# First attention of an eight-stage kernel: one values block per step, maxima paired across heads, masks on VectorE, operands through DRAM

## The chip, the cores and the metric

The kernel runs on one core of a Trainium2 chip. The time is that of the device for one execution, in microseconds (us). The change is judged by the median of such runs. Engines are named as the profile names them: PE (TensorE; PEld are its weight loads), DVE (VectorE), ACT (ScalarE), POOL (GpSimd), SP (SyncE, which issues the DMAs here). PSUM has eight banks of 128 x 512 floats. PE writes them; DVE and ACT read them.

## The reference

Four residual blocks over x of 2048 x 128: an attention with rotary positions (16 heads of 8), a tree feed-forward, an attention with a low-rank key and value projection (16 heads of 64), and the feed-forward again. Only the first is touched:

```python
qkv = layernorm(x) @ Wqkv + bqkv                 # x: 2048 x 128
q, k = rope(q), rope(k)                          # 16 heads of 8
scores = jnp.einsum('bhqd,bhkd->bhqk', q, k) * 8 ** (-0.5)
scores = jnp.where(causal, scores, -jnp.inf)
weights = jax.nn.softmax(scores, axis=-1)
x = x + einsum('bhqk,bhkd->bhqd', weights, v) @ Wproj + bproj
```

The softmax's maximum is taken for every query over all of its keys, so the scores are computed twice: once with queries on the partitions, for the maxima, and once with keys on the partitions, for the exponentials.

## The kernel before

`AttentionA` handles the heads in four groups `gr` of four, and the queries in four chunks `j` of 512. The sixteen pairs (j, gr) are its items c. An item has 4 (j + 1) steps, one for each tile `kt` of 128 keys, 160 steps n in all. A step has two half steps, h = 2n + p, one for each pair p of the group's heads (heads 2p and 2p + 1).

**Operands.** `vector_project`, `scalar_project` and `gpsimd` make, per chunk c, rotated queries and keys in two parts, a rounded one (`hi`, ACT, L602) and the rest (`lo`, POOL, L582), in `a_part[c % 2]`. The tiles `a_q[gr]` and `a_k[gr]` (128 x 2048) hold for each head a strip of 32 partitions: three slots of 8 rows, hi, lo, hi of the queries against hi, hi, lo of the keys, and in row 24 the negated maximum against a row of ones. `sync_load` fills them with copies of 8 partitions each, one for each head, slot and operand: 96 per chunk (L552). The parts of chunk c + 2 wait for the copies of chunk c (L578, L600). After the copies of chunk c it issues, in `sync_rows`, the negated maxima of chunk c - 1's items (L564), four copies an item, each item when DVE has its row ready. The queue is in order. POOL first fills all of `a_k` with ones (L572).

**Maxima.** `plan` spreads jobs over the half steps by hand. A job ("max", c, t, ch, p) is one piece of up to 512 keys for 128 queries and one pair: two matmuls (L729) into two of the three banks in `m` (`SLOTS` = 3), and two reduces on DVE (L655). A piece at the diagonal (a corner, 128 of the 320 jobs) also gets eight small matmuls that add the mask (L737), four for each head. PE may write a bank when DVE has reduced what was in it: before a job it waits until all but one of the earlier pieces are done. Ten jobs and the first row come before the first step (`early`); the others are spread so that item c's row is ready three steps ahead of its first scores; 310 jobs fall on half steps 0 to 253, none later. A "row" job turns the negated maxima of an item (L745) and DVE writes them to `mrow` (L668). A "turn" job turns an item's finished output (L751, DVE L675 and L678).

**A half step** on PE, in this order: the scores of pair p for step n (two matmuls into two of the banks `s`, L765; for an item's first they wait for its row), the jobs that `plan` put there, and the values of pair p for step n - 2 (`values`, L780; two matmuls of 9 columns into 32-partition strips of bank `pv`, each two instructions in the trace). ACT makes the exponentials of the two heads at once (L612) into `a_p`, POOL clears the masked corner in diagonal steps (L590). When an item's last values are done, DVE copies `pv` to `ot` (L689), and the next item's first values wait for that.

What a half step is, in the code (`tensor`, from L792):

```python
for h, jobs in enumerate(self.at):
    n, p = divmod(h, 2)
    if n < self.NS:
        self.scores(nc, pe, n, p)
    for job in jobs:
        self.tensor_job(nc, pe, job)
    if 0 <= n - self.LAG < self.NS:
        self.values(nc, pe, n - self.LAG, p)
```

## Time and profile before

| | us |
|---|---|
| median of 3 runs | 2308.2 (2307.72 to 2308.43) |
| the profiled execution | 2289.48 |
| its span, first to last instruction | 2287.8 |
| PE busy | 2004.2 (88%), 10428 matmuls |
| DVE busy | 1390.5 (61%) |
| ACT busy | 1289.9 (56%) |
| POOL busy | 772.0 (34%) |
| mean granted clock of PE | 0.858 |

Busy times are those of the profiled execution. The clock is a share of full speed: 1.00 is 2.4 GHz, 0.50 is 1.2 GHz. Matmuls are pipelined and the ends of their bars are modelled, so a matmul's start tells more than its end: the start of the next block tells how long PE was held.

### The profile page before, as it was taken

To read this page: it belongs to the slowest core of one execution; us is meant where nothing else is said; L and a number is where in the kernel's file an instruction comes from. 1 tells how busy PE (TensorE), PEld (TensorE's weight loads), DVE (VectorE), ACT (ScalarE), POOL (GpSimd) and SP (SyncE) were. 2 spreads that over 40 slices of the span, in tenths; PEclk is the share of its full clock that TensorE was granted. 3 is DMA by queue.
4 is the path that set the end of the run, shared out by engine and by line. 5 is a ranking of instruction groups with operands and counts; after the bars stand their busy time and mean duration, and the time that the engine had idled before them with its cause. 6 is when DMAs were issued, how large, how long until landed. Compare 5 with 4: busy or idle time off the path is not lost. (4 is left out here: it accounts for less than half of the span.)

```text
span 2287.8 us, 34607 instructions
## 1 busy us (share of the span) xinstructions
PE 2004.2 (88%) x10428; PEld 1138.2 (50%) x10428; DVE 1390.5 (61%) x2567; ACT 1289.9 (56%) x2325; POOL 772.0 (34%) x709
## 2 busy tenths in 40 slices
PE   4118899999999996976999999999999999998798
PEld 2113323222222223754666666666666666666675
DVE  4215566665755206666677777777777776773665
ACT  1001233443543473753788777877777887875176
POOL 2001100000000002760455455555555554554176
PEclk8555577876966796996999999999999999999899
DMA  3110101000000000000000000000000000002200
GB/s 123 25 19 9 21 1 25 4 1 1 1 1 1 1 1 9 1 0 5 8 13 13 10 12 10 10 12 11 11 10 12 10 12 10 10 10 67 92 1 18
DMA packets 51526, 34.96 MB, mean 15 GB/s; under 512 B 38993, under 2 KB 44881, under 8 KB 50897
## 3 DMA queue, kind: packets, MB, share of 16 engines
q1 hardware_dynamic: 51408, 33.62, 5.5%
q8 instruction: 46, 0.75, 0.1%
q14 instruction: 72, 0.58, 0.1%
HBM read 17.48 MB, written 9.44 MB: 12 GB/s over the span
## 5 line engine op out<-in xcount | busy, mean ns | idle before, releaser
L208 POOL TENSOR_TENSOR lo<-pb,hi 128x512 fp32r<-128x512 f32 (+3 forms) x432 | 522.1, 1222 | 558.1 <-ACT hi L199 557.9
L612 ACT ACTIVATE a_p<-banks 128x1024 f32<-128x1024 f32 (+3 forms) x320 | 286.1, 896 | 417.8 <-PE banks L765 417.4
L655 DVE TENSOR_REDUCE a_mpart<-banks 128x1 f32<-128x512 f32 (+3 forms) x640 | 360.8, 606 | 262.1 <-PE banks L737 141.1
L409 PE MATMUL banks<-hi,b_v 128*66 128x512 f32 (+3 forms) x1280 | 461.7, 368 | 0.8 <-POOL lo L208 0.6
L306 ACT ACTIVATE pb<-banks 128x512 f32<-128x512 f32 (+3 forms) x640 | 341.2, 533 | 214.4 <-PE banks L343 101.3
L243 DVE TENSOR_REDUCE mpart<-banks 128x1 f32<-128x512 f32 (+3 forms) x640 | 373.8, 605 | 138.1 <-PE banks L360 98.7
L343 PE MATMUL banks<-b_q,b_k 128*128 128x512 f32 (+7 forms) x1280 | 373.9, 373 | 13.1 <-ACT pb L306 8.1
L780 PE MATMUL banks<-a_p,a_v 128*9 128x512 f32 (+3 forms) x1280 | 370.4, 667 | 5.6 <-DVE a_ot L689 5.6
L199 ACT ACTIVATE hi<-pb 128x512 fp32r<-128x512 f32 (+3 forms) x640 | 358.1, 560 | 0.0
L590 POOL TENSOR_SCALAR_AFFINE_SELECT a_p<-a_p 128x256 f32<-128x256 f32 x128 | 52.3, 408 | 651.3 <-ACT a_p L612 651.3
L343 PEld LDWEIGHTS banks<-b_q,b_k 128*128 128x128 f32 (+1 forms) x1280 | 226.4, 190 | 77.9 <-ACT pb L306 19.2
L729 PE MATMUL banks<-a_k,a_q 24*128 24x512 f32 (+3 forms) x640 | 179.2, 557 | 95.7 <-DVE a_v L640 59.9
L765 PEld LDWEIGHTS banks<-a_q,a_k 25*128 25x128 f32 x640 | 71.1, 219 | 363.9 <-issue 225.5
L360 PE MATMUL banks<-b_k,b_q 128*128 128x512 f32 (+3 forms) x640 | 232.4, 399 | 18.1 <-DVE mpart L243 16.6
L208 DVE TENSOR_TENSOR lo<-pb,hi 128x512 fp32r<-128x512 f32 (+2 forms) x208 | 191.3, 920 | 66.6 <-ACT hi L199 65.2
L409 PE MATMUL banks<-lo,b_v 128*66 128x512 f32 (+3 forms) x640 | 230.2, 360 | 0.0
L765 PE MATMUL banks<-a_q,a_k 25*128 25x512 f32 (+3 forms) x640 | 181.2, 563 | 50.7 <-DMA a_q<-a_mrow 50.6
L409 PEld LDWEIGHTS banks<-hi,b_v 128*66 128x66 f32 x1280 | 178.5, 140 | 57.9 <-issue 1.9
L1304 POOL TENSOR_TENSOR lo<-f_msk,hi 128x512 fp32r<-128x512 f32 x128 | 161.9, 1288 | 76.5 <-ACT hi L1278 76.5
L360 PEld LDWEIGHTS banks<-b_k,b_q 128*128 128x128 f32 x640 | 121.2, 195 | 61.3 <-DVE mpart L243 41.4
L729 PEld LDWEIGHTS banks<-a_k,a_q 24*128 24x128 f32 x640 | 78.2, 242 | 123.5 <-DVE a_v L640 60.1
L1270 ACT ACTIVATE f_act<-banks,bin 128x512 f32<-128x512 f32 x128 | 86.5, 689 | 48.0 <-PE banks L1226 43.8
(119 smaller groups left out, 2306.6 us busy)
## 6 DMA issues: line engine op xcount, KB each, us to landing
att_b<-b_att SPq DMA_DIRECT2D x64, 128.0 KB, 2.0
pb<-att_b SPq DMA_DIRECT2D x16, 512.0 KB, 3.3
a_q<-a_part SPq DMA_DIRECT2D x192, 16.0 KB
a_k<-a_part SPq DMA_DIRECT2D x192, 16.0 KB
b_wh<-in_w_heads SPq DMA_DIRECT2D x17, 128.0 KB, 2.1
a_tables<-in_cos SPq DMA_DIRECT2D x1, 1024.0 KB, 5.6
a_tables<-in_sin SPq DMA_DIRECT2D x1, 1024.0 KB, 7.7
win<-in_win SPq DMA_DIRECT2D x1, 1024.0 KB, 9.1
```

The lines of the kernel that those rows point to most:

```text
L199: nc.scalar.activation(g.hi[:, n % NB, off:C], g.pb[:, n % NB, off:C], ACT.Copy)\
L208: where.tensor_tensor(g.lo[:, n % NB, off:C], g.pb[:, n % NB, off:C], g.hi[:, n % NB, off:C].bitcast(F32), ALU.subtract)\
L243: nc.vector.tensor_reduce(g.mpart[:, i, ch:ch + 1], self.sm[m % 2][:, 0:w], axis=AX.X, op=ALU.max).then_inc(self.mx_done, 1)
L306: nc.scalar.activation(g.pb[:, n % NB, off:C], self.st[n % 2][:, off:C], ACT.Exp, scale=self.D ** -0.5).then_inc(self.exp_done, 1)
L343: mm = nc.tensor.matmul(out[:, off:C], k[:, kt * P:(kt + 1) * P], q[:, j * C + off:(j + 1) * C], start=i == 0, stop=i == len(pairs) - 1 an ...
L360: mm = nc.tensor.matmul(out[:, 0:w], self.q_max[1 - b][:, i * P:(i + 1) * P], self.k_max[1 - b][:, ch * C:ch * C + w], start=True, stop=no ...
L409: mm = nc.tensor.matmul(self.pv[j % 2][0:v.shape[1], off:C], v, e, start=kt == 0 and i == 0, stop=n == LAST_UNIT[j] and i == len(prods) - ...
L612: nc.scalar.activation(self.p[:, n % self.NBUF, 2 * p:2 * p + 2, off:C], self.s[:, 2 * p:2 * p + 2, off:C], ACT.Exp, scale=DA ** -0.5)\
L655: nc.vector.tensor_reduce(self.mpart[:, c % 2, 2 * p + i, t, ch:ch + 1], self.m[(m + i) % self.SLOTS][:, 0:w], axis=AX.X, op=ALU.max)\
L729: mm = nc.tensor.matmul(self.m[(m + i) % self.SLOTS][:, 0:w], self.q[gr][rows, q0:q0 + P], self.k[gr][rows, ch * C:ch * C + w], start=True ...
L765: mm = nc.tensor.matmul(self.s[:, i, off:C], self.k[gr][rows, kt * P:(kt + 1) * P], self.q[gr][rows, j * C + off:(j + 1) * C], start=True, ...
L780: mm = nc.tensor.matmul(self.pv[32 * i:32 * i + DA + 1, off:C], self.v[:, kt, gr * self.HG + i, 0:DA + 1], self.p[:, n % self.NBUF, i, off ...
```

## The change

Five things, all in the first attention:

- `sync_load` writes each part of a chunk whole (128 partitions) to a DRAM tensor `stacks` (operand, head, 32 rows, 2048), three copies an operand, waits for them, and loads each group's 128 x 512 block of `a_q` and `a_k` with one copy, eight a chunk. Rows 24 to 31 of `stacks` are filled with ones from DRAM at the start, on SP, behind the tables and before the later weights; POOL's fill goes. The parts of chunk c + 2 wait for the three copies of each operand of chunk c.
- `plan` swaps the two pairs of a piece wherever the first would be of the same pair as the half step's scores. The turns come a half step earlier.
- The mask matmuls go. For a corner DVE adds a mask of 128 x 512 (`mask_wide`) and takes the maximum in one instruction, whose output goes back to the bank.
- `values` runs once per step, in its first half step, for all four heads, and waits for both pairs' exponentials.
- The copy of `pv` to `ot` goes from DVE to ACT (`take`), between the two exponentials of the step in whose first half step the item's last values are issued.

```diff
--- before.py
+++ after.py
@@ -449,13 +449,13 @@
...
-    STAGED = 16 * 2 * 3 * HG
...
+        self.stacks = g.stacks
...
-        self.rcp = sb("a_rcp", [P, TPC, self.HG], F32)
+        self.rcp = sb("a_rcp", [P, 2, TPC, self.HG], F32)
...
+        self.v_ones = sem(f"{name}_v_ones")
...
-        self.staged = [[sem(f"{name}_staged{i}_{gr}") for gr in range(self.G)] for i in range(2)]
+        self.spilled = [sem(f"{name}_spilled{i}") for i in range(2)]
+        self.staged = [[sem(f"{name}_staged{c}_{gr}") for gr in range(self.G)] for c in range(NC)]
...
@@ -518,12 +520,20 @@
...
+                job, other = todo[done], todo[done + 1] if done + 1 < len(todo) else todo[done]
+                if job[0] == "max" and job[4] == h % 2 and other[:4] == job[:4]:
+                    todo[done], todo[done + 1] = other, job
                 self.at[h].append(todo[done])
...
+        self.first_max = [min(todo.index(("max", c, 0, 0, p)) for p in range(2)) for c in range(len(self.ITEMS))]
+        self.first_max = [todo[at] for at in self.first_max]
+        self.last_max = [max(todo.index(("max", c, TPC - 1, j, p)) for p in range(2))
+                         for c, (j, gr) in enumerate(self.ITEMS)]
+        self.last_max = [todo[at] for at in self.last_max]
         for c, n in enumerate(self.LAST):
-            self.at[2 * (n + self.LAG) + 3].insert(0, ("turn", c))
+            self.at[2 * (n + self.LAG) + 2].insert(0, ("turn", c))
...
@@ -540,18 +550,22 @@
 
     def sync_load(self, sp):
 
-        sp.wait_ge(self.filled, 1)
+        sp.wait_ge(self.filled, 32)
         for c in range(NC):
-            for which, (dst, order) in enumerate(((self.q, self.Q_PARTS), (self.k, self.K_PARTS))):
+            cols = slice(c * C, (c + 1) * C)
+            for which, order in enumerate((self.Q_PARTS, self.K_PARTS)):
                 sp.wait_ge(self.hi_done, 2 * c + which + 1)
                 sp.wait_ge(self.lo_done, 2 * c + which + 1)
+                for slot, part in enumerate(order):
+                    sp.dma_start(self.stacks[which, :, slot * DA:(slot + 1) * DA, cols],
+                                 self.part[c % 2][:, which, part, :].bitcast(F32))\
+                        .then_inc(self.spilled[which], 16)
+            for which, dst in enumerate((self.q, self.k)):
+                sp.wait_ge(self.spilled[which], 48 * (c + 1))
                 for gr in range(self.G):
-                    for slot, part in enumerate(order):
-                        for i in range(self.HG):
-                            row, src = 32 * i + slot * DA, 32 * gr + i * DA
-                            sp.dma_start(dst[gr][row:row + DA, c * C:(c + 1) * C].bitcast(F32),
-                                         self.part[c % 2][src:src + DA, which, part, :].bitcast(F32))\
-                                .then_inc(self.staged[c % 2][gr], 16)
+                    sp.dma_start(dst[gr][:, cols].bitcast(F32),
+                                 self.stacks[which, gr * self.HG:(gr + 1) * self.HG, :, cols])\
+                        .then_inc(self.staged[c][gr], 16)
             if c >= 1:
                 self.sync_rows(sp, c - 1)
...
@@ -568,16 +582,13 @@
...
     def gpsimd(self, nc, pool):
-        for gr in range(self.G):
-            ins = nc.gpsimd.memset(self.k[gr][:, :].bitcast(F32), 1.0)
-        ins.then_inc(self.filled, 1)
-        nc.gpsimd.memset(self.v[:, :, :, DA:], 1.0).then_inc(self.filled, 1)
+        nc.gpsimd.memset(self.v[:, :, :, DA:], 1.0).then_inc(self.v_ones, 1)
...
             if c >= 2 and which == 0:
-                for gr in range(self.G):
-                    pool.wait_ge(self.staged[c % 2][gr], self.STAGED * (c // 2))
+                for spilled in self.spilled:
+                    pool.wait_ge(spilled, 48 * (c - 1))
...
@@ -597,8 +608,8 @@
...
             if c >= 2 and which == 0:
-                for gr in range(self.G):
-                    act.wait_ge(self.staged[c % 2][gr], self.STAGED * (c // 2))
+                for spilled in self.spilled:
+                    act.wait_ge(spilled, 48 * (c - 1))
...
@@ -606,12 +617,21 @@
         for n in range(self.NS):
             off = self.offset(n)
             for p in range(2):
+                if p == 1 and n - self.LAG in self.LAST:
+                    self.take(nc, act, self.LAST.index(n - self.LAG))
                 act.wait_ge(self.st_ready, 2 * n + p + 1)
                 if n >= self.NBUF:
-                    act.wait_ge(self.pv_done, 2 * (n - self.NBUF) + p + 1)
+                    act.wait_ge(self.pv_done, n - self.NBUF + 1)
                 nc.scalar.activation(self.p[:, n % self.NBUF, 2 * p:2 * p + 2, off:C],
                                      self.s[:, 2 * p:2 * p + 2, off:C], ACT.Exp, scale=DA ** -0.5)\
                     .then_inc(self.exp_done, 1)
+        self.take(nc, act, len(self.LAST) - 1)
+
+    def take(self, nc, act, c):
+        act.wait_ge(self.pv_done, self.LAST[c] + 1)
+        if c >= 2:
+            act.wait_ge(self.m_ready, self.index["turn", c - 2] + 1)
+        nc.scalar.activation(self.ot[:, c % 2, :], self.pv, ACT.Copy).then_inc(self.ot_taken, 1)
 
 
     def vector_project(self, nc, dve):
@@ -647,15 +667,19 @@
...
-            w = self.width(c, t, ch)
-            if c >= 2 and t == 0 and ch == 0 and p == 0:
+            w, corner = self.width(c, t, ch), ch == self.ITEMS[c][0]
+            if c >= 2 and job == self.first_max[c]:
                 dve.wait_ge(self.negm_ready, c - 1)
             for i in range(2):
                 dve.wait_ge(self.m_ready, m + i + 1)
-                nc.vector.tensor_reduce(self.mpart[:, c % 2, 2 * p + i, t, ch:ch + 1],
-                                        self.m[(m + i) % self.SLOTS][:, 0:w], axis=AX.X, op=ALU.max)\
-                    .then_inc(self.m_done, 1)
-            if t == TPC - 1 and ch == self.ITEMS[c][0] and p == 1:
+                top = self.mpart[:, c % 2, 2 * p + i, t, ch:ch + 1]
+                piece = self.m[(m + i) % self.SLOTS][:, 0:w]
+                if corner:
+                    nc.vector.tensor_tensor_reduce(piece, piece, self.g.mask_wide[:, C - w:C], 1.0, LOWEST,
+                                                   ALU.add, ALU.max, top).then_inc(self.m_done, 1)
+                else:
+                    nc.vector.tensor_reduce(top, piece, axis=AX.X, op=ALU.max).then_inc(self.m_done, 1)
+            if job == self.last_max[c]:
...
@@ -672,21 +696,19 @@
...
-            nc.vector.reciprocal(self.rcp[:, :, :], out[:, :, :, DA]).then_inc(self.rcp_done, 1)
+            if c >= 2:
+                dve.wait_ge(self.m_done, self.index["turn", c - 2] + 1)
+            nc.vector.reciprocal(self.rcp[:, c % 2, :, :], out[:, :, :, DA]).then_inc(self.rcp_done, 1)
...
     def vector(self, nc, dve):
         for job in self.early:
             self.vector_job(nc, dve, job)
-        for h, jobs in enumerate(self.at):
-            for c, n in enumerate(self.LAST):
-                if h == 2 * (n + self.LAG) + 2:
-                    dve.wait_ge(self.pv_done, 2 * n + 2)
-                    nc.vector.tensor_copy(self.ot[:, c % 2, :], self.pv).then_inc(self.ot_taken, 1)
+        for jobs in self.at:
             for job in jobs:
                 self.vector_job(nc, dve, job)
 
@@ -720,25 +742,14 @@
...
-            if t == 0 and ch == 0 and p == 0:
-                pe.wait_ge(self.staged[j % 2][gr], self.STAGED * (j // 2 + 1))
-            w = self.width(c, t, ch)
-            q0, corner = (TPC * j + t) * P, ch == j
+            if job == self.first_max[c]:
+                pe.wait_ge(self.staged[j][gr], 32)
+            w, q0 = self.width(c, t, ch), (TPC * j + t) * P
             for i in range(2):
                 rows = slice(32 * (2 * p + i), 32 * (2 * p + i) + self.KM)
-                mm = nc.tensor.matmul(self.m[(m + i) % self.SLOTS][:, 0:w], self.q[gr][rows, q0:q0 + P],
-                                      self.k[gr][rows, ch * C:ch * C + w], start=True, stop=not corner)
-                if not corner:
-                    mm.then_inc(self.m_ready, 1)
-            if corner:
-                for r in range(4):
-                    for i in range(2):
-                        rows = slice(32 * (2 * p + i), 32 * (2 * p + i) + 32)
-                        mm = nc.tensor.matmul(self.m[(m + i) % self.SLOTS][:, w - P:w],
-                                              g.mask_rows[rows, 0, r, :], g.mask_rows[rows, 1, r, :],
-                                              start=False, stop=r == 3)
-                        if r == 3:
-                            mm.then_inc(self.m_ready, 1)
+                nc.tensor.matmul(self.m[(m + i) % self.SLOTS][:, 0:w], self.q[gr][rows, q0:q0 + P],
+                                 self.k[gr][rows, ch * C:ch * C + w], start=True, stop=True)\
+                    .then_inc(self.m_ready, 1)
...
@@ -766,17 +777,17 @@
...
-    def values(self, nc, pe, n, p):
+    def values(self, nc, pe, n):
         c, kt = self.STEPS[n]
         j, gr = self.ITEMS[c]
         off = self.offset(n)
         if n in self.DIAGONAL:
-            pe.wait_ge(self.mask_done, 2 * self.DIAGONAL.index(n) + p + 1)
+            pe.wait_ge(self.mask_done, 2 * self.DIAGONAL.index(n) + 2)
         else:
-            pe.wait_ge(self.exp_done, 2 * n + p + 1)
-        if kt == 0 and p == 0 and c >= 1:
+            pe.wait_ge(self.exp_done, 2 * n + 2)
+        if kt == 0 and c >= 1:
             pe.wait_ge(self.ot_taken, c)
-        for i in (2 * p, 2 * p + 1):
+        for i in range(self.HG):
             mm = nc.tensor.matmul(self.pv[32 * i:32 * i + DA + 1, off:C],
                                   self.v[:, kt, gr * self.HG + i, 0:DA + 1],
                                   self.p[:, n % self.NBUF, i, off:C], start=kt == 0,
@@ -785,7 +796,7 @@
...
-        pe.wait_ge(self.filled, 2)
+        pe.wait_ge(self.v_ones, 1)
...
@@ -795,8 +806,8 @@
                 self.scores(nc, pe, n, p)
             for job in jobs:
                 self.tensor_job(nc, pe, job)
-            if 0 <= n - self.LAG < self.NS:
-                self.values(nc, pe, n - self.LAG, p)
+            if p == 0 and 0 <= n - self.LAG < self.NS:
+                self.values(nc, pe, n - self.LAG)
...
-        mask_rows = sb("mask_rows", [P, 2, TPC, P], BF16)
+        mask_wide = sb("mask_wide", [P, C], F32)
...
+        g.stacks = nc.dram_tensor("qk_stacks", (2, H, 32, T), F32, kind="Internal").ap()
...
+                for which in range(2):
+                    sp.dma_start(att.stacks[which, :, att.KM:, :], t["ones"]).then_inc(att.filled, 16)
...
-    mask_rows = np.zeros((TPC, P // TPC, 2, TPC, P), np.float32)
-    for r in range(TPC):
-        mask_rows[:, :, 0, r] = np.eye(P, dtype=np.float32)[32 * r:32 * r + 32]
-        mask_rows[:, :, 1, r] = masks[32 * r:32 * r + 32, 1]
-    mask_rows = mask_rows.reshape(P, 2, TPC, P)
...
+        "mask_wide": np.concatenate([np.zeros((P, C - P), np.float32), masks[:, 1]], axis=1),
+        "ones": np.ones((H, 32 - 3 * DA, T), np.float32),
```

## Rows read from the trace of the kernel before

**Rows 1.** Stretches of the span: length; busy us (instructions) by engine; PE clock, DMA share, GB/s.

```profile
0.00:100.06 100.06, 24.20 (x81) 13.05 (x82) 29.24 (x79) 7.56 (x12) 15.29 (x15) 0.71 0.28 81
...
100.06:159.75 59.69, 10.83 (x101) 6.73 (x102) 8.45 (x22) 2.12 (x3) 1.43 (x2) 0.50 0.13 24
...
159.75:776.90 617.15, 574.60 (x3138) 178.93 (x3138) 371.51 (x686) 225.86 (x255) 45.96 (x111) 0.68 0.03 6
...
776.90:865.00 88.10, 87.23 (x423) 20.65 (x421) 3.72 (x11) 60.52 (x66) 7.36 (x19) 1.00 0.00 1
...
865.00:2287.80 1422.80, 1307.33 (x6688) 918.84 (x6688) 977.62 (x1771) 993.82 (x1990) 701.94 (x564) 0.95 0.05 15
```

**Rows 2.** PE's waits up to 880 us: who waited, for whom; total, times, longest.

```profile
PE banks L729 <- DVE a_v L640: 59.9, 1, 59.9
...
PE banks L765 <- DMA a_q<-a_mrow: 50.6, 2, 43.8
```

**Rows 3.** SP's queue (start, us, instruction), and a DMA issue (KB, us to landing).

```profile
26.93 32.20 SPq L552 DMA_DIRECT2D a_q<-a_part  x48
...
156.21 52.30 SPq L564 DMA_DIRECT2D a_q<-a_mrow  x16
...
a_tables<-in_sin SPq DMA_DIRECT2D x1, 1024.0 KB, 7.7
```

**Rows 4.** Timeline: half steps, scores and maxima of the same pair, full clock, then lower.

```profile
603.28 0.50 PE L765 MATMUL banks<-a_q,a_k 25*128 25x512 f32 x2
...
603.95 1.03 PE L780 MATMUL banks<-a_p,a_v 128*9 128x512 f32 x4
...
604.91 0.50 PE L765 MATMUL banks<-a_q,a_k 25*128 25x512 f32 x2
...
732.19 0.79 PE L765 MATMUL banks<-a_q,a_k 25*128 25x512 f32 x2
...
735.15 0.79 PE L765 MATMUL banks<-a_q,a_k 25*128 25x512 f32 x2
```

**Rows 5.** Timeline: half steps, scores and maxima of different pairs, first at the lower clock.

```profile
668.25 0.79 PE L765 MATMUL banks<-a_q,a_k 25*128 25x512 f32 x2
...
668.25 0.79 PE L729 MATMUL banks<-a_k,a_q 24*128 24x512 f32 x2
...
668.97 1.88 PE L780 MATMUL banks<-a_p,a_v 128*9 128x512 f32 x4
...
670.78 0.49 PE L765 MATMUL banks<-a_q,a_k 25*128 25x512 f32 x2
...
671.35 6.88 DVE L655 TENSOR_REDUCE a_mpart<-banks 128x1 f32<-128x512 f32 x10 [0.95 <-PE banks L729]
...
672.18 0.49 PE L765 MATMUL banks<-a_q,a_k 25*128 25x512 f32 x2
```

**Rows 6.** Stretches, as in rows 1: first items, a same-pair run, an other-pair run.

```profile
175.00:290.00 115.00, 98.19 (x566) 37.55 (x566) 59.63 (x122) 24.79 (x34) 11.83 (x29) 0.50 0.08 15
...
709.00:725.00 16.00, 16.00 (x46) 3.17 (x44) 7.35 (x12) 6.01 (x6) 0.00 (x0) 0.50 0.00 1
...
670.70:677.70 7.00, 7.00 (x42) 1.48 (x40) 5.91 (x10) 4.89 (x5) 0.00 (x0) 1.00 0.01 2
```

**Rows 7.** Timeline of 0.15 and 0.15 us: the matmuls of one values block.

```profile
791.12 0.60 PE L780 MATMUL banks<-a_p,a_v 128*9 128x512 f32 x2
...
791.55 0.60 PE L780 MATMUL banks<-a_p,a_v 128*9 128x512 f32 x2
```

**Rows 8.** Timeline: reduces back to back, and the matmul that waited for a bank.

```profile
693.20 2.56 DVE L655 TENSOR_REDUCE a_mpart<-banks 128x1 f32<-128x512 f32 x4
...
693.93 0.50 PE L729 MATMUL banks<-a_k,a_q 24*128 24x512 f32 x2
```

**Rows 9.** Timeline: two exponentials back to back.

```profile
697.32 2.09 ACT L612 ACTIVATE a_p<-banks 128x1024 f32<-128x1024 f32 x2 [0.86 <-PE banks L765]
```

**Rows 10.** Groups by line: a two-operand DVE instruction that reads a bank.

```profile
L629 DVE SCALAR_TENSOR_TENSOR a_tmp<-banks,ba,a_tables 128x512 f32<-128x512 f32 x16 | 11.2, 741 | 62.3 <-POOL a_part L582 57.4 <-PE banks L702 4.9
```

7 lines of the change are left out of this document (3 added, 4 removed).

## The prediction

> **What bounds the kernel now.** I read the busy time of each engine by stage first. Five stretches cover the whole span [rows 1]: 0 to 100.06 us and 100.06 to 159.75 us, in which TensorE (PE) is busy 24.2 and 10.8 us only; 159.75 to 776.90, the steps of first attention that carry maxima (PE busy 574.6 of 617.2 us, VectorE (DVE) 371.5, ScalarE (ACT) 225.9, mean granted clock 0.68); 776.90 to 865.00, the steps after the last maximum (PE 87.2 of 88.1 us); and everything behind 865.0, which the change leaves alone. So four fifths of the change's ground is bound by PE, and the first 160 us by something that is no engine.
>
> The waits name it. PE stands 59.9 us for the last values of `vector_project` (L640) and 43.8 us for a row that DMA brings into `a_q` [rows 2]. Both are SyncE's (SP's) queue: 48 small copies take it 32.2 us, 0.67 us each, four such groups stand between 26.93 and 156.16 us, and only then come the row copies at 156.21 [rows 3].
>
> Inside the steps, the timeline of PE shows what a half step (one pair of heads) costs. Where scores and maxima belong to the same pair they follow each other: a half step is 1.63 us at the full clock, of which the values take 0.96 (603.95 to 604.91), and 2.96 us at the lower level [rows 4]. Where they belong to different pairs, both start at the same moment, and the half step is 2.53 us at the lower level and 1.40 at the full one [rows 5]. Worked through, the plan has, of the 254 half steps with maxima, 96 that begin with the same pair and 158 with the other. The clock goes with it in part: a same-pair run stands at 0.50 for 16 us [rows 6], though another runs at the full level (matmuls of 0.50 instead of 0.79 us) [rows 4]; an other-pair run begun at the lower level is at the full one a half step later [rows 5] and stays at 1.00; the first items, narrow and full of masks, stay at 0.50 for 115 us [rows 6]. The two levels are 1.2 and 2.4 GHz.
>
> **The change, part by part.** I take the profiled execution: 2289.5 us, of which the span is 2287.8; the median of the runs shown is 2308.2, 18.7 us more, and I carry a difference of the profile over to the median unchanged.
>
> *Staging.* Removed: 384 copies of 0.67 us. Added per chunk: 6 spills and 8 loads of 256 KB. I give each the 0.67 us of a copy now, 9 us of issue; they move 3.67 MB, at 289 GB/s (81 at a share of 0.28 [rows 1]) about 13 us. Neither a spill nor a reload that depends on it is in the trace; a landing takes 7.7 us at most (a 1 MB table among many loads [rows 3]) and about 1 us at least (four row copies of 0.6 us issue are in after 3.5 [rows 2, 3]). I take 3 us. POOL loses four memsets, SP gains two fills of 1 MB, ahead of the later weights; they land while the projection runs. The path: chunk 0's q parts exist at 26.9 us, k parts at 29.4; spilled at 34, loaded at 40. ACT and POOL wait for the spills, no longer for copies into q and k, so chunks 2 and 3 are projected without the 57 us pause, and PE may start at 43. The early maxima and row 0 took 59.7 less the 43.8 of the wait, 16 us [rows 1, 2]; without their mask matmuls I give them 12, so row 0 is ready at 55; SP, which has issued chunk 1 by then, brings it in 3.5 us as at 156.21 to 159.75. First scores at **59 us**, not 159.75: 101 us less. Bounds 52 and 80. Queued behind SP's new waits are the rows of chunk j and the next chunk; chunk 2 starts when row 3 is out (half step 11) and is done some 15 us later, before row 4 (half step 23).
>
> *Maxima against the other pair, and values once per step.* In every half step scores and maxima now start together, 0.44 us (1.40 less 0.96) instead of 0.67 at the full clock [rows 4, 5]. The values of two heads are two matmuls that start together at 791.12 and two more at 791.55 [rows 7]: heads in different column strips overlap completely. I take four heads at the same 0.96 us. PE then needs 0.44 + 0.96 + 0.44 = 1.84 us a step instead of 2.8 to 5.9. It stops being the bound, and the next limit is **the loop between DVE and PE over three banks**. From the trace: a reduce every 0.64 us (2.56 for four), the next pair's matmul 0.09 us behind the first reduce (693.20 + 0.64 + 0.09 = 693.93) [rows 8], and DVE starts 0.57 us behind the matmul (670.78 to 671.35) [rows 5]. With t = 0 at the reduce of the odd half: matmuls of the even half at 0.73, its reduce at 1.30, values 1.17 to 2.13, matmuls of the odd half at 2.13, its reduce at 2.70. So 2.70 us a step, 1.35 a half step, against an average of 617.15 / 254 = 2.43 now. ACT's two exponentials, 2.09 us [rows 9], fit in.
>
> *The sum for the steps with maxima.* DVE's busy time there is 371.5 us. Less 14 copies of `ot` that go to ACT, each taken as a reduce of 512 columns (9), plus the masking. That operation is not in the trace: 256 of the 640 reduces become a two-operand instruction; the nearest rows are the plain reduce, 0.64 us apart [rows 8], and a two-operand one out of a bank, 741 ns [rows 10]. I take the difference, 0.1 us, for the first of each of 128 pairs (the second runs while PE answers), 13 us; the bounds are 0 and 0.3 us on all 256 (77 us). That makes 375. Overhead of the loop: a full pair's 1.35 less its two reduces of 0.64 is 0.07, x 217 = 15; for the narrow pairs, which wait for PE longer than they reduce, I estimate 0.17 x 90 = 15; 14 turns at 0.8 (four transposes that DVE waits for) 11, 15 rows at 0.3, 5. Sum 421. The 1024 mask matmuls leave PE and pay nothing beyond this, since PE is not the bound. Clock: at the lower level the same chain gives 0.64 + 0.09 + 0.72 + 1.81 + 0.87 = 4.13 us a step (0.72 from 668.25 to 668.97, values 1.81 = 2.53 less that, 0.87 = 0.57 and the 0.30 that a matmul is longer) [rows 5], 0.71 more per half step. I grant the 32 first half steps (wide maxima few, 22 us) and two half steps behind each of 12 turns (17 us): 39. So **460 us** instead of 617.2. Bounds: 370 (DVE without a gap) and 560 (two thirds of it at the lower level).
>
> *ACT's new wait.* ACT takes `ot` between the exponentials of one step, and waits for the values that PE issued in that step's first half. Behind it stands one exponential, and for that the next scores of its pair. PE's values of the next item come a half step later than before and 1.3 us or more behind, while I estimate the copy at 0.7 us, DVE's own time for it on the timeline; the stall of PE for `ot` (5.6 us in all) goes. With ACT not the bound I cost it at nothing while maxima run; in the last 33 steps, where ACT is the bound, twice 0.7 us.
>
> *The last steps.* 24 full steps at 2.12 us (ACT) = 51, 8 diagonal ones at an estimated 1.55 = 12.4, two copies and the drain 4: **68 us** instead of 88.1. Row 15 is issued three steps ahead of its scores, 4.4 to 6.3 us, and needs about 5: at most 1 us lost.
>
> Sum: 59 + 460 + 68 = 587 us at the point that was 865.0, **278 us less**. Profile 2011.5, median **2030**.
>
> **Rivals.**
> *The clock stays low.* For it: now each turn is followed by a lower clock in most items, and under the new bound PE idles a third of a step; the first 115 us of steps ran wholly at 0.50 [rows 6]. Against it: the other-pair run rises at once [rows 5], and the last steps, which carry scores and values alone, hold 1.00 [rows 1]. Price: 0.71 x 222 less the 17 above = 141, plus 33 steps at 3.25 instead of 2.12 = 37: 2208 in full, 2120 for half of it. Chance 0.12. The Trainium skill, page "TensorE: Matmul & The Clock Gate", section "Why this matters for your kernels", says that idle gaps between bursts of matmuls send the clock back to its lower level, and by it this rival gains; whether gaps this short do so no row here shows.
>
> *Four heads overlap only two by two.* Then values take 1.82 us in one piece, PE stands in its order behind them, and the odd half's reduce comes at 3.55 instead of 2.70: 0.85 x 111 steps = 94, and the last steps at 2.68: 18. 2142, and the change has not done what it says. For it: the trace shows no more than two heads at once. Against it: four matmuls in four row strips (scores and maxima) do start together [rows 5]. Chance 0.12.
>
> *The reloads run on few DMA engines.* Now a copy of 8 partitions moves 24 GB/s at a share of 0.13 of sixteen engines, 11.5 GB/s for a busy one; the first 100 us show 81 at 0.28, 18 GB/s [rows 1]. If the reload, whose DRAM side is 4 heads x 32 rows, used four engines, it would take 3.6 to 5.7 us and a chunk's eight 29 to 46 instead of 8; the row copies stand behind chunk 1, so the start slips by 36 to 70 us, and row 4 behind chunk 2 by up to 15. 2066 to 2115. Against it: one stride serves all 128 rows. Chance 0.15. The skill's page "DMA: Bandwidth & Descriptors", in "Why a DMA increments its semaphore by 16 and not by 1", lets the slowest dimension of both sides set the number of engines; with that dimension taken as the 4 heads it is this rival.
>
> *Slower than before:* masking on DVE costs so much that DVE alone eats the gain. 278 us over 256 instructions is 1.1 us each: it decides from a mean of 1.7 us instead of 0.6. The nearest two-operand row is 0.74 us [rows 10]. 2308 and more; chance 0.01.
>
> *Better:* clock full throughout, narrow pairs without overhead: 460 becomes 405, 1975; chance 0.07.
>
> **How the numbers follow.** Forecast case 0.50 (2000 to 2065 by its own bounds), few engines 0.15, clock 0.12, two by two 0.12, better 0.07, slower 0.01, mixtures 0.03. The range from 1975 to 2145 holds the forecast, few engines, two by two and half of the clock case, and leaves out some 0.15. About 0.2% is what a measurement here can tell from no change. Faster 0.98, same 0.005, slower 0.015.
>
> **What would show it.** PE's long waits before 160 us gone and first scores near 59; SP with 14 copies a chunk; scores and maxima of every half step starting together; the eight matmuls of the values within 1.03 us; reduces of full steps every 1.35 us a pair and DVE busy over 80% of that stretch; a clock above 0.9 from the fifth item on; the masking instruction at 0.65 to 0.8 us for 512 columns; last steps at 2.1 us; the part behind unchanged at 1422.8 us. Most likely to be wrong: the clock, then the masking, then the reloads.

## The result

The changed kernel takes 2128.7 us (median of 4 runs, 2122.43 to 2130.05) where the kernel before takes 2308.3 beside it: a ratio of 0.921, 95% interval 0.918 to 0.924. It is 180 us faster; 278 were forecast, and the 2030 us predicted are 99 too few. The span of the profiled execution fell by 159.5 us (2287.8 to 2128.3), 118.5 less than forecast.

The stretches of the changed kernel, with the columns of [rows 1]. The second ends with the last maximum, the third with the last values. The clock of a stretch is a mean over time: a value between 0.50 and 1.00 is time at the lower level and time at the full one.

```profile
0.00:59.90 59.90, 30.59 (x102) 16.01 (x102) 39.14 (x121) 10.10 (x15) 10.85 (x13) 0.86 0.77 264
59.90:633.00 573.10, 487.12 (x2208) 146.50 (x2208) 380.14 (x910) 223.83 (x268) 44.58 (x111) 0.50 0.04 14
633.00:699.40 66.40, 62.37 (x415) 17.06 (x411) 1.60 (x6) 57.04 (x67) 6.81 (x17) 0.89 0.00 1
699.40:2128.30 1428.90, 1310.58 (x6688) 919.32 (x6688) 983.14 (x1770) 992.33 (x1991) 700.82 (x564) 0.95 0.05 15
```

| us | before | forecast | after |
|---|---|---|---|
| to the first scores | 159.75 | 59 | 59.9 |
| steps with maxima | 617.2 | 460 | 573.1 |
| last steps | 88.1 | 68 | 66.4 |
| all behind | 1422.8 | 1422.8 | 1428.9 |

Two of the three terms came out within 2 us. Nearly the whole miss (113.1 of 118.5) is in the steps with maxima, and the row says where to look: the granted clock is 0.50 over the 573 us, against 0.68 before, though DVE's busy time (380 us) is the one forecast. Two whole steps of PE's timeline there:

```profile
601.79 0.79 PE L776 MATMUL banks<-a_q,a_k 25*128 25x512 f32 x2
601.80 0.79 PE L750 MATMUL banks<-a_k,a_q 24*128 24x512 f32 x2
602.39 0.62 PE L776 MATMUL banks<-a_q,a_k 25*128 25x512 f32 x2
603.41 0.79 PE L750 MATMUL banks<-a_k,a_q 24*128 24x512 f32 x2 [0.39 <-DVE a_mpart L681]
604.13 1.90 PE L791 MATMUL banks<-a_p,a_v 128*9 128x512 f32 x8
605.96 0.79 PE L776 MATMUL banks<-a_q,a_k 25*128 25x512 f32 x2
605.96 0.79 PE L750 MATMUL banks<-a_k,a_q 24*128 24x512 f32 x2
606.56 0.62 PE L776 MATMUL banks<-a_q,a_k 25*128 25x512 f32 x2
607.57 0.80 PE L750 MATMUL banks<-a_k,a_q 24*128 24x512 f32 x2 [0.39 <-DVE a_mpart L681]
608.30 1.90 PE L791 MATMUL banks<-a_p,a_v 128*9 128x512 f32 x8
```

The order of the work is the one described: scores and maxima of the first half start together (601.79), those of the second wait 0.39 us for DVE, and the eight matmuls of all four heads' values are one block of 1.90 us. A step is 4.17 us (601.79 to 605.96 from scores to scores, 604.13 to 608.30 from values to values), where the prediction's chain gave 4.13 for the lower level and 2.70 for the full one. The chain was right; the level was not. But for 3.6 us from 357.25 on (matmuls of 0.50 instead of 0.79 us, behind 5 us without a gap; the fall at 360.83 follows two waits of 0.62 and 0.46 us), the clock comes up only when the maxima are over. Stretches of 10, 5 and 5 us around that point:

```profile
630.00:640.00 10.00, 9.52 (x54) 3.10 (x54) 2.61 (x9) 6.49 (x9) 1.17 (x3) 0.50 0.00 0
640.00:645.00 5.00, 5.00 (x32) 0.99 (x24) 0.00 (x0) 2.65 (x3) 0.00 (x0) 0.61 0.01 3
645.00:650.00 5.00, 4.58 (x30) 1.16 (x26) 0.00 (x0) 4.84 (x6) 0.00 (x0) 1.00 0.00 2
```

PE is busy throughout 640 to 645 and at the full level behind it, and stays there though it waits for ACT again. Its waits between 59.9 and 633 us, the first rows of that view:

```profile
PE banks L750 <- DVE a_mpart L678: 46.9, 87, 1.0
PE banks L750 <- DVE a_mpart L681: 38.3, 84, 0.7
PE banks L776 <- DMA a_q<-a_mrow: 4.2, 1, 4.2
```

Some 85 us of waits for DVE in 171 pieces of half a microsecond, none over 1.0. So three readings were open: the clock is low because of these gaps (G); it is low because of what the matmuls are (few rows of the array in use), whatever the gaps (L, later S); or the clock hardly matters and DVE, with its new masking instruction, is the bound (D).

### The profile page after: what moved, and what is told of

Same layout as the page of the kernel before. It is cut to its first block and busy times, and to the rows that moved or that the text cites. A ratio compares the mean times of both kernels' runs of the same rounds, so it can differ in the third digit from the quotient of the medians.

```text
span 2128.3 us, 32509 instructions
## 1 busy us (share of the span) xinstructions
PE 1890.7 (89%) x9404; PEld 1098.9 (52%) x9404; DVE 1404.0 (66%) x2807; ACT 1283.3 (60%) x2341; POOL 763.1 (36%) x705
## 5 line engine op out<-in xcount | busy, mean ns | idle before, releaser
L625 ACT ACTIVATE a_p<-banks 128x1024 f32<-128x1024 f32 (+3 forms) x320 | 272.4, 894 | 362.2 <-PE banks L776 360.9
L681 DVE TENSOR_REDUCE a_mpart<-banks 128x1 f32<-128x512 f32 x384 | 247.4, 686 | 124.2 <-PE banks L750 123.1
L750 PE MATMUL banks<-a_k,a_q 24*128 24x512 f32 (+3 forms) x640 | 232.5, 723 | 94.2 <-DVE a_mpart L678 52.7
L208 DVE TENSOR_TENSOR lo<-pb,hi 128x512 fp32r<-128x512 f32 (+2 forms) x208 | 197.3, 949 | 66.6 <-ACT hi L199 65.2
L791 PE MATMUL banks<-a_p,a_v 128*9 128x512 f32 (+3 forms) x1280 | 239.8, 838 | 0.3 <-POOL a_p L601 0.2
L776 PEld LDWEIGHTS banks<-a_q,a_k 25*128 25x128 f32 x640 | 80.2, 282 | 223.2 <-issue 176.1
L750 PEld LDWEIGHTS banks<-a_k,a_q 24*128 24x128 f32 x640 | 91.2, 282 | 194.4 <-DVE a_mpart L681 97.7
L678 DVE CUSTOM_DVE_ANT_0 banks<-banks,mask_wide 128x128 f32<-128x128 f32 (+3 forms) x256 | 121.3, 515 | 64.3 <-PE banks L750 63.5
```

What stands on the lines that cost most here:

```text
L208: where.tensor_tensor(g.lo[:, n % NB, off:C], g.pb[:, n % NB, off:C], g.hi[:, n % NB, off:C].bitcast(F32), ALU.subtract)\
L625: nc.scalar.activation(self.p[:, n % self.NBUF, 2 * p:2 * p + 2, off:C], self.s[:, 2 * p:2 * p + 2, off:C], ACT.Exp, scale=DA ** -0.5)\
L681: nc.vector.tensor_reduce(top, piece, axis=AX.X, op=ALU.max).then_inc(self.m_done, 1)
L750: nc.tensor.matmul(self.m[(m + i) % self.SLOTS][:, 0:w], self.q[gr][rows, q0:q0 + P], self.k[gr][rows, ch * C:ch * C + w], start=True, sto ...
L776: mm = nc.tensor.matmul(self.s[:, i, off:C], self.k[gr][rows, kt * P:(kt + 1) * P], self.q[gr][rows, j * C + off:(j + 1) * C], start=True, ...
L791: mm = nc.tensor.matmul(self.pv[32 * i:32 * i + DA + 1, off:C], self.v[:, kt, gr * self.HG + i, 0:DA + 1], self.p[:, n % self.NBUF, i, off ...
```

## The experiments

Each kernel is the changed one with an edit, of which the main lines are shown. The stretches of all of them, in us, from their profiled executions (granted clock in brackets), beside the medians of 4 or 5 runs; the first scores start between 57.6 and 61.5 us in each. The runs were made in four comparisons, each beside the kernel before, whose median was 2308.3, 2295.3, 2301.4 and 2302.6 us in them; a difference between medians of two comparisons has no interval of its own.

| kernel | with maxima | last steps | median |
|---|---|---|---|
| changed | 573.1 (0.50) | 66.4 | 2128.7 |
| values per pair | 475.0 (0.82) | 90.1 | 2053.3 |
| useless scores | 633.0 (0.50) | 67.1 | 2188.0 |
| masks on PE | 612.4 (0.51) | 68.3 | 2170.6 |
| staging alone | 599.6 (0.70) | 90.4 | 2193.6 |
| filler 128 x 128 | 639.7 (0.74) | 65.5 | 2215.3 |
| filler 128 x 9 | 615.7 (0.75) | 67.5 | 2180.8 |
| filler 24 x 128 | 701.5 (0.50) | 67.9 | 2258.9 |
| merged at the end | 476.2 (0.81) | 69.1 | 2033.8 |
| plan's order | 584.3 (0.50) | 67.7 | 2143.3 |
| per pair, plan's order | 560.6 (0.70) | 92.9 | 2126.7 |
| per pair, values ahead | 707.2 (0.66) | 93.1 | 2266.9 |
| merged at the end, masks on PE | 501.7 (0.82) | 72.2 | 2072.7 |

**Values per pair.** The values of each pair again in that pair's half step. The copy of the output on ACT moves half a step with them, to the next step's first half.

```diff
-            if p == 0 and 0 <= n - self.LAG < self.NS:
-                self.values(nc, pe, n - self.LAG)
+            if 0 <= n - self.LAG < self.NS:
+                self.values(nc, pe, n - self.LAG, p)
```

> The changed kernel with one part undone: the values of each pair of heads again in that pair's half step (two blocks of PE work a step instead of one); staging, order of the maxima and masking on DVE stay. In the changed kernel the steps with maxima (59.9 to 633 us) ran at a granted clock of 0.50, 4.17 us a full step, with PE busy 8.5 to 9.3 us of 10. Theory G (the clock is low because PE waits for DVE inside every step; PE without gaps would bring it up): here PE has more work, at the full level 2 x 1.40 = 2.8 us a full step, which is no less than the loop over DVE needs, so it has no gaps, the clock rises and the stretch takes 400 to 470 us instead of 573, in spite of the added work; the last steps go back from 66 to about 88: 1980 to 2060 in all. Rival L (the clock stays low whatever the gaps are, since the matmuls of maxima with 24 rows do it): a full step is 2 x 2.53 = 5.06 us, the stretch 640 us or more, 2200 to 2240 in all. Rival D (DVE with its accumulator reads is the bound, the clock hardly matters): the stretch stays at 573, the last steps add 22, 2150.

Measured: 2053.3 us (2049.79 to 2055.67), ratio to the kernel before 0.893 (0.889 to 0.897): undoing this part of the change makes it 75 us faster. PE's timeline, a full step and a half:

```profile
471.80 1.03 PE L791 MATMUL banks<-a_p,a_v 128*9 128x512 f32 x4
472.76 0.50 PE L776 MATMUL banks<-a_q,a_k 25*128 25x512 f32 x2
472.77 0.50 PE L750 MATMUL banks<-a_k,a_q 24*128 24x512 f32 x2
473.20 1.03 PE L791 MATMUL banks<-a_p,a_v 128*9 128x512 f32 x4
474.16 0.50 PE L776 MATMUL banks<-a_q,a_k 25*128 25x512 f32 x2
474.17 0.50 PE L750 MATMUL banks<-a_k,a_q 24*128 24x512 f32 x2
474.59 1.03 PE L791 MATMUL banks<-a_p,a_v 128*9 128x512 f32 x4
```

A half step is 1.40 us without a gap (471.80 to 473.20), at the full level; the stretch is

```profile
59.90:534.90 475.00, 434.58 (x2190) 116.48 (x2190) 375.96 (x905) 231.26 (x266) 44.28 (x109) 0.82 0.05 17
```

PE issues about the same instructions (2190) and DVE the same work (376 us), and the stretch is 98 us shorter. D falls: DVE isn't what makes 573 us of it. L falls as it was stated too. G's total (1980 to 2060) holds; the stretch, 475.0, is just above its 400 to 470. The 90.1 us behind are the other side: there the merged block is worth 24.

**Fillers.** If gaps are the cause, filling them must do what values per pair did. The first one:

```diff
             for job in jobs:
+                if fill and job[0] == "max":
+                    self.filler(nc, pe, n, p)
+                    fill = False
                 self.tensor_job(nc, pe, job)
```

> The changed kernel with useless matmuls added: ahead of the maxima of every half step, PE computes the scores of the other pair into their banks once too often (they are written again or come a half step early), where PE otherwise waits for DVE. Nothing else changes. Theory G (gaps of PE keep the clock low): PE's full step becomes 1.84 + 0.88 = 2.7 us at the full level, dense, the clock rises for most of the stretch and it takes 430 to 510 us instead of 573: 1990 to 2070 in all. Rival L (low whatever the gaps are): at the lower level the added matmuls are 1.6 us a full step and fill at most the 0.5 us of gap, so 4.17 becomes 5.2 to 5.4, the stretch 690 or more, 2230 to 2270. Rival D (DVE is the bound): the stretch stays at 573 as long as PE keeps up: 2130 to 2150.

Measured: 2188.0 us (2186.46 to 2190.88). PE is busy for 569.6 of 633.0 us and the clock does not move, as L had it; the time is 42 us below L's and above G's and D's. So filling is not enough, and the shape was varied next, in the same place and with 256 columns streamed in each (the diff is the matmul alone; K is 128, 128 or 24 rows, M 128, 9 or 128 columns):

```diff
+        nc.tensor.matmul(self.s[0:M, 2 * r, 0:256], g.wa[0:K, 4, 0:M], g.xnT[0:K, 0:256],
+                         start=True, stop=True)
```

> The changed kernel with one useless matmul ahead of the maxima of every half step, now of all 128 rows and 128 columns (256 elements long, f32, into a bank of the other pair's scores), about 0.85 us at the lower level: as long as the useless scores of the run before, whose 25 rows in two strips left the clock at 0.50 throughout (stretch with maxima 633 us, PE busy 0.90 of it). What is left of the theory of the gaps is a theory of shape, S: the clock counts PE's work only where it uses many rows of the array (the values with 128), and the values' share of the time in the changed kernel (1.9 of 4.17 us) is too small, while it is 3.6 of 5.06 with values per pair. By S the clock rises in most of the wide steps and the stretch takes 440 to 520 us instead of 573: 2000 to 2080 in all. By rival B (values per pair brought the clock up because the longest wait of PE became shorter or because the loop itself got tighter, whatever the rows) the clock stays at 0.50 and the stretch takes 630 to 660: 2185 to 2215.

> As the filler of 128 rows and 128 columns, in the same place and for the same length, but 9 columns wide, the shape of one head's values. If rows alone count (S), it raises the clock as the 128-column one does: 2000 to 2080. If the cells in use count (rows times columns), it stays near 0.50: 2185 to 2215, and the 128-column filler alone rises.

> As the filler of 128 rows and 128 columns, in the same place and for the same length, but of 24 rows in one strip. By S the clock stays at 0.50 and the stretch takes 630 to 660 us: 2185 to 2215, as with the useless scores. If it rises here too (2000 to 2080), rows have nothing to do with it and the useless scores failed for another reason (their two waits for ACT, 21 us).

Measured: 2215.3 us (2190.96 to 2263.97; the profiled one 2191.0, with a clock of 0.891 over the whole execution, the longest one 0.854), 2180.8 (2174.12 to 2182.32) and 2258.9 (2254.49 to 2261.68). The stretches with maxima, in this order, below the one with useless scores:

```profile
59.90:692.90 633.00, 569.57 (x2702) 207.22 (x2704) 378.88 (x906) 223.80 (x267) 44.04 (x109) 0.50 0.04 12
```

```profile
59.90:699.64 639.74, 605.77 (x2703) 232.25 (x2703) 376.95 (x906) 232.88 (x267) 44.85 (x110) 0.74 0.04 12
```

```profile
59.90:675.63 615.73, 578.33 (x2700) 162.67 (x2702) 376.11 (x906) 231.55 (x266) 44.17 (x110) 0.75 0.04 13
```

```profile
59.90:761.35 701.45, 662.05 (x2704) 285.86 (x2700) 378.89 (x906) 233.29 (x267) 44.93 (x110) 0.50 0.04 11
```

All four add some 495 matmul instructions in one place. With 128 rows the granted clock goes from 0.50 to 0.74 and 0.75; with 24 or 25 rows it stays at 0.50, even where PE has no gap at all. That is this stretch of the 24-row filler, 40 us:

```profile
700.00:740.00 40.00, 39.95 (x156) 16.54 (x156) 18.35 (x36) 14.88 (x16) 0.00 (x0) 0.50 0.00 0
```

So G as it stood falls, and among these four the clock goes with the rows. Three limits. By time alone the 128-row fillers look like rival B (2185 to 2215); it is the clock that speaks against it. Columns aren't shown not to matter: in the first 280 us of the stretch the clock is 0.54 with 128 columns and 0.65 with 9, the filler holds PE for 1.15 and 0.95 us at the lower level, and the runs of the first spread over 73 us. And the 24-row filler differs from the 128-row ones in how it overlaps too: it starts beside scores and maxima (all three at 701.90).

No filler pays for itself. The times expected of the 128-row ones (2000 to 2080) were 100 us or more too low, since a filler stands between scores and maxima, which then no longer start together; a full step at the full level is 3.73 us here (427.06 to 430.79), where the chain without a filler has 2.70:

```profile
427.06 0.51 PE L776 MATMUL banks<-a_q,a_k 25*128 25x512 f32 x2
427.51 0.60 PE L784 MATMUL banks<-xnT,wa 128*9 128x256 f32 x2
428.04 0.50 PE L750 MATMUL banks<-a_k,a_q 24*128 24x512 f32 x2
430.79 0.50 PE L776 MATMUL banks<-a_q,a_k 25*128 25x512 f32 x2
```

The time of the 24-row one, 2258.9, was also missed (2185 to 2215): its full step at the lower level is 5.31 us (701.90 to 707.21), 1.14 more than without it.

**Gaps with many rows.** The edit is against the kernel with values per pair.

```diff
+            ahead = p == 1 and n < self.NS and not any(job[0] == "turn" for job in self.at[h + 1])
+            if ahead and 0 <= n - self.LAG < self.NS:
+                self.values(nc, pe, n - self.LAG, p)
             for job in jobs:
                 self.tensor_job(nc, pe, job)
-            if 0 <= n - self.LAG < self.NS:
+            if not ahead and 0 <= n - self.LAG < self.NS:
                 self.values(nc, pe, n - self.LAG, p)
```

> The kernel with values per pair, but in the odd half steps the values come before the maxima instead of behind them: the same matmuls, in an order in which DVE has to wait longer between the maxima of the two halves and PE afterwards for DVE. It tells gaps from rows. A full step at the full level should be about 3.3 us with some 0.4 to 0.5 of gaps for PE, 14% of it: more than the 11% of the changed kernel (0.47 of 4.17 us). Theory S (the clock follows the share of time in which all 128 rows work): the values still take 1.93 of 3.3 us, so the clock stays at the full level in the wide steps: granted clock of the stretch 0.78 or more, the stretch 510 to 570 us, 2090 to 2150 in all. Theory G (gaps): the clock falls to 0.50 as in the changed kernel and a full step is 5.1 to 5.6 us: the stretch 640 or more, over 2210.

Measured: 2266.9 us (2263.09 to 2290.05), above what theory S gave; in the range of G's time, but with a granted clock of 0.66 that is neither's. PE's timeline at the full level, and behind it two stretches, one at the lower and one at the full level:

```profile
751.79 0.50 PE L750 MATMUL banks<-a_k,a_q 24*128 24x512 f32 x2 [0.48 <-DVE a_mpart L678]
752.22 1.03 PE L791 MATMUL banks<-a_p,a_v 128*9 128x512 f32 x4
753.18 0.50 PE L776 MATMUL banks<-a_q,a_k 25*128 25x512 f32 x2
753.61 1.03 PE L791 MATMUL banks<-a_p,a_v 128*9 128x512 f32 x4
754.58 0.50 PE L750 MATMUL banks<-a_k,a_q 24*128 24x512 f32 x2
754.91 0.40 PE L776 MATMUL banks<-a_q,a_k 25*128 25x512 f32 x2
755.86 0.50 PE L750 MATMUL banks<-a_k,a_q 24*128 24x512 f32 x2 [0.54 <-DVE a_mpart L681]
```

```profile
540.00:580.00 40.00, 36.63 (x106) 9.21 (x106) 17.29 (x40) 12.74 (x13) 0.00 (x0) 0.50 0.00 0
740.00:760.00 20.00, 17.29 (x82) 4.27 (x80) 12.34 (x25) 10.15 (x11) 0.82 (x2) 1.00 0.00 1
```

Part of the miss is my working: scores and maxima no longer start together, so a full step at the full level is 4.07 us (751.79 to 755.86) and not 3.3. The rest is the clock. It can stand at the full level with gaps of 0.54 us in every step (740 to 760), so gaps alone do not bring it down; and it stands at the lower one for 40 us on end though the values, on all 128 rows, take 20.0 of them, so rows alone do not hold it up. Both together aren't enough either. The kernel before, at the end of its steps with maxima, has half steps of the same pair [rows 4]; over 56 us PE has no gap, the values take 34.4 us of them, and the clock is 0.53:

```profile
720.00:776.00 56.00, 56.00 (x202) 13.46 (x204) 22.88 (x38) 18.78 (x20) 2.04 (x5) 0.53 0.00 1
```

So the level goes neither with the gaps alone nor with the rows alone, and no run here isolates the measure that decides; it is left open.

**The other parts, one by one.** The maxima in the plan's order, in the changed kernel and in the one with values per pair, by taking this swap out:

```diff
-                if job[0] == "max" and job[4] == h % 2 and other[:4] == job[:4]:
-                    todo[done], todo[done + 1] = other, job
```

> The changed kernel with one part undone: the maxima of a half step in the order of the plan, so that 96 of the 254 half steps begin with the pair whose scores they follow. If order is worth what rows showed, a same-pair start costs 0.23 us at the full level (1.63 less 1.40) and 0.43 at the lower one (2.96 less 2.53); the changed kernel is at the lower one, but half of PE's wait for DVE can take it up: 20 to 40 us more, 2150 to 2170. If DVE alone sets the pace, nothing: 2128 to 2140.

> The kernel with values per pair, with the plan's order of the maxima as well; what is left of the change is the staging, masking on DVE and the copy of the output on ACT. PE is without gaps there (half steps of 1.40 us), so the order has its price in full: 96 x 0.23 to 96 x 0.43, 22 to 41 us, 2075 to 2095. If the clock falls for it too (time with few rows grows), 2100 to 2130.

Measured: 2143.3 us (2142.62 to 2145.19), 15 more than the changed kernel, between the two cases (2150 to 2170, 2128 to 2140); and 2126.7 (2121.04 to 2139.89), 73 more than with values per pair, about twice the sum alone (22 to 41) and inside the case "the clock falls for it too" (2100 to 2130). In the second kernel the order costs its matmul time and the clock (0.82 to 0.70 in the stretch). In the first kernel the clock stood at 0.50 with either order, and the price is 11 us of the stretch.

The masks of the maxima, back on PE in the changed kernel and in the fastest one:

```diff
-                    nc.vector.tensor_tensor_reduce(piece, piece, self.g.mask_wide[:, C - w:C], 1.0, LOWEST,
-                                                   ALU.add, ALU.max, top).then_inc(self.m_done, 1)
+            if corner:
+                for r in range(4):
+                    for i in range(2):
+                        rows = slice(32 * (2 * p + i), 32 * (2 * p + i) + 32)
+                        mm = nc.tensor.matmul(self.m[(m + i) % self.SLOTS][:, w - P:w],
+                                              g.mask_rows[rows, 0, r, :], g.mask_rows[rows, 1, r, :],
+                                              start=False, stop=r == 3)
```

> The changed kernel with one part undone: the corners of the maxima are masked again by four small matmuls a head on PE and reduced plainly on DVE (256 two-operand reduces with accumulator reads become plain reduces; 1024 mask matmuls come back). Theory G (the clock follows PE's gaps): the wide steps have no corners and stay at 0.50; PE gains work in the narrow ones, DVE loses about 36 us of accumulator reads: 2120 to 2170 in all. Rival D (DVE's dearer masking is where the forecast gain went): faster than the changed kernel by 20 to 45 us, 2085 to 2110.

> The fastest kernel so far (values per pair while maxima run, merged behind them) with the masks of the maxima back on PE. 128 pairs of corner pieces get eight small matmuls of 32 rows, 0.32 us of PE each pair at the full level: 41 us where PE is the bound, less some of it in the narrow steps in which PE waits for DVE anyway. Sum alone: 2055 to 2075. Theory S adds that this is time with few rows, as were the useless matmuls of 24 rows, so that the clock falls in more of the items: 2085 to 2140. Faster than 2033 only if DVE's accumulator reads (36 us) were on the path.

Measured: 2170.6 us (2167.67 to 2171.75), 42 more than the changed kernel, and 2072.7 (2063.56 to 2079.46), 39 more than the fastest. So masking on DVE earns some 40 us in both kernels, and D falls a second time. In the second the sum alone was enough: the clock of the stretch held (0.82), against theory S.

Staging through DRAM as the only change to the kernel before:

> The kernel before with the staging through DRAM alone; values per pair, order of the maxima, masks on PE and the copy of the output on DVE as before. My working gives the staging 101 us (first scores at 59 instead of 159.75 us) and nothing else: 2207 us, or 2200 to 2225. If the steps that follow are not the same for starting earlier (chunks 2 and 3 are staged beside them, the clock stands differently), it is another number: up to 20 us either way. If the staging gave less than the trace of the changed kernel suggests, over 2230, more of the saving is in the steps.

Measured: 2193.6 us (2175.29 to 2203.83), the kernel before beside it 2295.3 (2288.87 to 2309.64): 102 us less by the medians (90 to 112 by the interval of the ratio), where the working gave 101. That is in part luck. The time is below the expected 2200 to 2225, the kernel before ran 13 us faster here than where 2207 was worked out from, and in the profiled execution, the fastest of the four, the first scores start at 61.45 us instead of 159.75 (98 us) while the stretch is 599.6 us against 617.2.

**The best of both.** Values per pair as long as maxima run, four heads in one block behind them (the edit is against the kernel with values per pair):

```diff
+        self.SPLIT_TO = last // 2 - self.LAG
+        split = n <= self.SPLIT_TO
-        for i in (2 * p, 2 * p + 1):
+        for i in (2 * p, 2 * p + 1) if split else range(self.HG):
```

> The kernel with values per pair, but from the step on in which no maxima are left the values of all four heads in one block again. The run with values per pair had 475.0 us with maxima and 90.1 behind; the changed kernel 573.1 and 66.4. If the two stretches do not touch each other (all theories), 475 and 66 to 70: 2030, or 2024 to 2040, the best of the three. If the clock falls in the last steps for merging them, nothing is won: 2045 or more.

Measured: 2033.8 us (2031.47 to 2037.82), ratio to the kernel before 0.882 (0.876 to 0.888). Its stretches with maxima and behind:

```profile
59.90:536.10 476.20, 436.56 (x2186) 116.12 (x2188) 375.13 (x902) 230.53 (x266) 44.19 (x109) 0.81 0.05 16
536.10:605.19 69.09, 63.29 (x426) 17.49 (x425) 3.03 (x11) 57.89 (x69) 7.66 (x19) 0.93 0.00 1
```

It beats both kernels, the changed one by 95 us, and has each form of the values in the stretch where that form is the faster.

## Why the prediction was right and where it was wrong

*Staging: right.* First scores at 59.90 us for a forecast of 59; alone, the staging brings them from 159.75 to 61.45. SP's queue shows it, four of its rows:

```profile
27.31 4.35 SPq L560 DMA_DIRECT2D qk_stacks<-a_part  x6
31.71 2.50 SPq L566 DMA_DIRECT2D a_q<-qk_stacks  x4
35.36 1.74 SPq L566 DMA_DIRECT2D a_k<-qk_stacks  x4
56.15 2.66 SPq L578 DMA_DIRECT2D a_q<-a_mrow  x4
```

The 32.20 us of [rows 3] are the copies of one operand; a chunk had two such groups, and it has 4.35 + 2.50 + 1.74 us of issue here. The row copies go at 56.15 instead of 156.21. The rival of few DMA engines did not come: between 46 and 52 us, when SP has waited for all spills so far and only reloads are left, the sixteen engines are busy for 0.91 of the time at 308 GB/s:

```profile
46.00:52.00 6.00, 2.74 (x8) 1.15 (x8) 4.69 (x19) 2.40 (x3) 2.49 (x2) 0.50 0.91 308
```

The Trainium skill, page "DMA: Bandwidth & Descriptors", section "Why a DMA increments its semaphore by 16 and not by 1", makes the slowest dimension set the number of engines; with that taken as the 4 heads of the DRAM side, this trace does not agree.

*Four heads in one block: right in length, wrong in worth.* Eight matmuls take 1.04 us at the full level, the forecast's "same 0.96" and the tail of the last:

```profile
648.53 1.04 PE L791 MATMUL banks<-a_p,a_v 128*9 128x512 f32 x8
```

The rival "two by two" falls. But the prediction's own numbers held what the merge was worth at the full level while maxima run: with values per pair PE needs 1.40 us a half step, 2.80 a step, and the prediction's chain with merged values needs 2.70. The merge could gain 0.1 us a step there, 11 us in all, and I wrote it up only as "it stops being the bound". The comparison to make was the new kernel with and without this edit, not the new kernel against the old.

*The clock: the step that failed.* I granted 39 us for the lower level, two half steps behind each turn and the first items, where the level was the lower one for all but 3.6 us. That rested on [rows 5] and [rows 6], other-pair runs that rise at once and stay. Those runs had the values of each pair in every half step, more than half of PE's time on 128 rows and no gaps. The new step has neither: the values are one block of 1.90 in 4.17 us, and PE waits for DVE. The rows were evidence for the order of the maxima and not for the order with merged values; the two experiments that change one of them (values per pair, 0.82; plan's order on top, 0.70) show that merging the values is what took the clock away. By which of its effects, the gaps or the mix, isn't shown. [rows 6] held a warning as well: its same-pair run has PE busy for 16.00 of 16 us, values in every half step, and a clock of 0.50. The rival "the clock stays low" had its chance at 0.12 and its price for the stretch at 141 more than 460, 601; measured 573.1, so it came nearly in full there, above the stated bound of 560. (That bound, "two thirds of it at the lower level", is by my own price 421 + 2/3 x 180 = 541.) Its second half, 37 us in the last steps, did not come: the clock rose 11 us behind the last maximum, as the row "against it" [rows 1] had said.

The Trainium skill, page "TensorE: Matmul & The Clock Gate", section "Why this matters for your kernels", lets idle gaps between bursts send the clock back, and it means gaps longer than any for DVE here (1.0 us at most). So I should not have counted it for the rival. The trace shows a low clock without such gaps: with pieces of half a microsecond in the changed kernel, and with none for 40 us with the 24-row filler.

*Masking on DVE: right.* The prediction took 13 us for it inside DVE's 375; DVE was busy 380.1 us, and 365.3 with the masks on PE, so 14.8 for it. The instruction, shapes apart:

```profile
L678 DVE CUSTOM_DVE_ANT_0 banks<-banks,mask_wide x256: 289/516/733, 44.0 to 632.2; 128x128 f32<-128x128 f32 x32, 128x256 f32<-128x256 f32 x32, 128x384 f32<-128x384 f32 x32, 128x512 f32<-128x512 f32 x32
L678 DVE DVE_READ_ACCUMULATOR2_ANT a_mpart<- x256: 138/141/144, 44.2 to 632.8; 128x1 f32 x128
```

At most 733 ns at 512 columns, inside the 0.65 to 0.8 us named, with a read of the accumulator of 141 ns behind each that I had not counted; the first of a pair's two reads lies beside the next instruction (44.23 us: the read and the second mask start together).

*ACT's copy of the output, the last steps: right.* A copy took 0.60 us for 0.7, and no wait of PE in the steps with maxima is for ACT; 66.4 us for 68. *Behind:* 1428.9 for 1422.8; the experiments' traces have 1424 to 1431 there, and the cause of the 6 us is open.

*From profile to median: wrong, in the other direction.* I carried 18.7 us from the profiled execution of before to the median. In four comparisons the kernel before ran from 2283.7 to 2317.9 us, with granted clocks of 0.868 to 0.847, the shorter time with the higher clock, while the changed kernel stays within 8 us: the 18.7 was the spread of the old kernel's clock, and has no place in a kernel that is at the lower level nearly all of that stretch. It hid 20 us of the error: the terms missed by 118.5 (113.1 in the maxima, 6.1 behind, the rest 0.7 less), the median by 98.7. The "about 0.2%" that a measurement can tell was too small as well: the medians of the kernel before alone differ by 0.6%.

*In all:* faster, as forecast with 0.98, and inside the range of 1975 to 2145, but by luck in the number: the range held because half of the clock rival was put into it, while the forecast's mechanism for the steps with maxima, PE at the full level, did not come.

## What to carry to other kernels

Cost an edit that takes work off an engine against the next limit of the new kernel, with and without that edit; here 2.80 against 2.70 us said that merging the values pays next to nothing as long as maxima run. Evidence that a stretch runs at the full TensorE clock holds only for the mix of matmuls in that stretch: with the values merged, the same order of scores and maxima ran at 0.50 instead of 0.82. An edit can be right in one stretch and wrong in the next, and the stretches can often be given different forms (2033.8 us here, against 2128.7 and 2053.3 for one form in both).

## What the runs showed that I had not expected

- Useless work on TensorE changed its clock, and its shape decided: a filler of 128 rows took the stretch's granted clock from 0.50 to 0.74 or 0.75; one of 24 rows left it at 0.50 with PE busy for 39.95 of 40 us.
- The same matmuls in two blocks a step, which hold PE longer than in one (2.80 against 1.84 us at the full level), made the stretch 98 us shorter.
- The order of the maxima is worth 73 us with values per pair and 15 with merged ones. The matmul time alone had been put at 22 to 41; the clock of the stretch, 0.82 against 0.70, goes with the rest.
- Eight matmuls of four heads in four column strips end 1.04 us after the start, as four matmuls of two heads do (1.03).
